# Attention across the four batch rows: per-token products by elementwise weighing, or by TensorE with block-diagonal weights

## What was changed

The stage keeps its chunks and its two-head steps, now 8 to a chunk. Scores of all 16 heads of a chunk share one PSUM bank, so that there is one softmax per chunk. The tokens of a chunk lie in 4 groups of 32 tokens by 4 rows, 128 in all. The weights are turned on TensorE (`turn_p`), VectorE makes of them, for each step, block-diagonal matrices of 128 keys by 128 queries by a product with an identity over the 32 tokens (`expand`, 128x1024), and TensorE multiplies v with them (`value`: 4 groups by 2 heads, each head in its own half of the columns); ScalarE moves the result out with v's bias (`lift`). `spread`, `weigh` and GpSimd's `add` are gone; v is projected with tokens on the partitions. The layer norm is cut in two (`measure`, `norm`), and GpSimd makes the inverse root between them by a power and one Newton step. xT is laid out by chunks; its readers in the two neighbouring stages follow. GpSimd's fill of q_stack writes float32 words of twice the width and comes in ahead of the last chunk's root.

```diff
+        xT_flat = xT[:].rearrange("p u n -> p (u n)")
+        xT_tiles = xT_flat.rearrange("p (c u n) -> p c u n", c=QT, u=B)
+        xT_groups = xT_flat.rearrange("p (r u m) -> p r u m", u=B, m=32)
...
-            units = 2 * QT
...
+            def pair(n):
+                return divmod(n, 8)
+
+            last = 8 * QT
+            for b in range(-13, last + 6):
+                f = b + 10
+                if b % 8 == 7 and 0 <= b + 1 < last:
+                    put("turn_p", (b + 1) // 8)
+                if 0 <= b < last:
+                    put("expand", *pair(b))
+                if b % 8 == 6 and 0 <= b + 2 < last:
+                    put("shift", (b + 2) // 8)
+                    put("exp", (b + 2) // 8)
+                if 0 <= f + 1 < last:
+                    put("product", *pair(f + 1))
+                if 0 <= b - 1 < last:
+                    put("value", *pair(b - 1))
+                    put("lift", *pair(b - 1))
+                if 0 <= f + 3 < last:
+                    put("q", *pair(f + 3))
+                    put("k", *pair(f + 3))
+                if 0 <= b + 4 < last:
+                    put("v", *pair(b + 4))
+                if 0 <= b - 3 < last:
+                    put("out", *pair(b - 3))
+                if 0 <= f < last:
+                    put("score", *pair(f))
+                if b % 8 == 6 and 0 <= b + 2 < last:
+                    put("share", (b + 2) // 8)
+                if b >= 10 and b % 8 in (2, 3, 4, 5):
+                    put(("outT", "turn", "measure", "norm")[b % 8 - 2], b // 8 - 1)
+                if b >= 13 and b % 8 == 5:
+                    put("back", b // 8 - 1)
             return order
...
+            own_keys = [half_of[:].rearrange("p s t d -> p (s t d)")[:, a:a + 1024] for half_of in (yt, hres) for a in (0, 1024)]
...
-                        if task in ("q", "k", "v"):
-                            j = 4 * (i % 2) + item[2]
+                        task, c = item[0:2]
+                        if task in ("q", "k"):
                             out, full = bank_e(*item)
-                            at = "qkv".index(task) * LP + j * P
-                            c = i // 2
-                            nc.tensor.matmul(out, in_w[:, at:at + P], xT[:, :, c * P:(c + 1) * P], start=True,
+                            at = "qk".index(task) * LP + item[2] * P
+                            nc.tensor.matmul(out, in_w[:, at:at + P], xT_flat[:, c * S:(c + 1) * S], start=True,
                                              stop=True).then_inc(full, 1)
+                        elif task == "v":
+                            part, g = divmod(item[2], G3)
+                            out, full = bank_e(*item)
+                            at = 2 * LP + part * 512
+                            nc.tensor.matmul(out, xT_flat[:, (c * G3 + g) * P:(c * G3 + g + 1) * P], in_w[:, at:at + 512],
+                                             start=True, stop=True).then_inc(full, 1)
                         elif task == "score":
-                            n, j = 4 * i + item[2], item[2]
+                            n, j = 8 * c + item[2], item[2]
                             if j == 0:
-                                since(pe, shifted, i)
+                                since(pe, shifted, c)
                             pe.wait_ge(multiplied, n + 1)
                             for s in range(B):
                                 last = nc.tensor.matmul(psA[32 * s:32 * s + 32, :], sum_heads[:, 32 * j:32 * j + 32],
-                                                        products[n % 2][:, s, :, :], start=j == 0, stop=j == 3,
-                                                        tile_position=(0, 32 * s))
+                                                        products[n % 2][:, s],
+                                                        start=j == 0, stop=j == 7, tile_position=(0, 32 * s))
                             last.then_inc(scored, 1)
-                        elif task == "spread":
...
+                        elif task == "turn_p":
+                            pe.wait_ge(shared, c + 1)
+                            since(pe, expanded, 8 * (c - 1))
+                            turn(pe, psM[:, c % 2, :], p3[:, c % 2, :].rearrange("p (g n) -> p g n", g=G3))\
+                                .then_inc(turned_p, 1)
+                        elif task == "value":
+                            n, j = 8 * c + item[2], item[2]
+                            pe.wait_ge(expanded, n + 1)
+                            wait_freed(pe, "v", c, G3 * (j // 4) + G3 - 1)
+                            since(pe, lifted, n - 1)
+                            weights = own_keys[n % 4].rearrange("p (h g n) -> p h g n", h=2, g=G3)
+                            for g in range(G3):
+                                for h in range(2):
+                                    at = (2 * j + h) * LD
+                                    last = nc.tensor.matmul(psM[LD * h:LD * h + LD, 2 + n % 2, g * P:(g + 1) * P],
+                                                            v3[:, g, at:at + LD], weights[:, h, g, :], start=True,
+                                                            stop=True, tile_position=(0, LD * h))
+                            last.then_inc(valued, 1)
                         elif task == "out":
-                            n, j = 4 * i + item[2], 4 * (i % 2) + item[2]
-                            pe.wait_ge(added, n + 1)
+                            n, j = 8 * c + item[2], item[2]
+                            pe.wait_ge(lifted, n + 1)
                             if j == 0:
-                                since(pe, out_taken, i // 2)
+                                since(pe, out_taken, c)
                             nc.tensor.matmul(psB[:, :], out_w[:, j, :], summed[n % 3], start=j == 0, stop=j == 7)\
                                 .then_inc(projected, 1)
...
-                        if task in ("q", "k", "v"):
-                            n, j = 4 * (i - 2) + item[2], 4 * (i % 2) + item[2]
+                        task, c = item[0:2]
+                        if task in ("q", "k"):
+                            j = item[2]
                             src, free = wait_full(act, *item)
-                            if i >= 2:
...
+                            since(act, multiplied, 8 * (c - 1) + j + 1)
+                            nc.scalar.activation({"q": q3, "k": k3}[task][:, j].rearrange("p s (g m) -> p g s m", g=G3),
+                                                 src.rearrange("p (g s m) -> p g s m", g=G3, s=B), ACT.Identity, bias=col(f"l3_b{task}", j, j + 1)).then_inc(free, 1)
+                        elif task == "v":
+                            part, g = divmod(item[2], G3)
+                            src, free = wait_full(act, *item)
+                            since(act, valued, 8 * (c - 1) + 4 * part + 4)
+                            nc.scalar.copy(v3[:, g, part * 512:(part + 1) * 512], src).then_inc(free, 1)
                         elif task == "exp":
-                            act.wait_ge(shifted, i + 1)
-                            nc.scalar.activation(p3[:, i % 2], p3[:, i % 2], ACT.Exp, scale=LD ** -0.5).then_inc(exped, 1)
+                            act.wait_ge(shifted, c + 1)
+                            nc.scalar.activation(p3[:, c % 2], p3[:, c % 2], ACT.Exp, scale=LD ** -0.5).then_inc(exped, 1)
+                        elif task == "lift":
+                            n, j = 8 * c + item[2], item[2]
+                            act.wait_ge(valued, n + 1)
+                            since(act, projected, n - 2)
+                            nc.scalar.activation(summed[n % 3], psM[:, 2 + n % 2, :], ACT.Identity,
+                                                 bias=col("l3_bv", j, j + 1)).then_inc(lifted, 1)
                         elif task == "outT":
-                            act.wait_ge(projected, 8 * (i + 1))
-                            if i:
-                                wait_full(act, "turn", i - 1)
-                            nc.scalar.activation(outT3, psB[:, :], ACT.Identity, bias=col("l3_bo")).then_inc(out_taken, 1)
+                            act.wait_ge(projected, 8 * (c + 1))
+                            if c:
+                                wait_full(act, "turn", c - 1)
+                            nc.scalar.activation(outT3.rearrange("p (s g m) -> p g s m", s=B, g=G3),
+                                                 psB[:, :].rearrange("p (g s m) -> p g s m", s=B, g=G3), ACT.Identity,
+                                                 bias=col("l3_bo")).then_inc(out_taken, 1)
                         elif task == "back":
                             src, free = wait_full(act, *item)
-                            nc.scalar.copy(xT[:, :, i * P:(i + 1) * P], src.rearrange("p (s n) -> p s n", s=B))\
+                            nc.scalar.copy(xT_flat[:, c * S:(c + 1) * S], src)\
                                 .then_inc(free, 1)
...
```

(119 more changed lines are left out.)

54 lines of the change are left out of this document (18 added, 36 removed).

## The program it belongs to

```python
def _L3_attn_ref(src, in_proj_weight, in_proj_bias, out_proj_weight, out_proj_bias):
    import jax, jax.numpy as jnp
    import numpy as np
    S, B, F = (256, 2, 128)
    H, D = (16, 64)
    P = H * D
    s, b, f = src.shape
    h, d = (H, D)
    qkv = jnp.einsum('sbf,pf->sbp', src, in_proj_weight) + in_proj_bias
    q, k, v = jnp.split(qkv, 3, axis=-1)

    def to_heads(x):
        return jnp.swapaxes(x.reshape(s, b * h, d), 0, 1)
    q = to_heads(q) / np.sqrt(d)
    k = to_heads(k)
    v = to_heads(v)
    attn = jnp.einsum('nsd,ntd->nst', q, k)
    attn = jax.nn.softmax(attn, axis=-1)
    out = jnp.einsum('nst,ntd->nsd', attn, v)
    out = jnp.swapaxes(out, 0, 1).reshape(s * b, h * d)
    out = out @ out_proj_weight.T + out_proj_bias
    return out.reshape(s, b, f)
...
x = _layernorm(x + _L3_attn_ref(x, L3_attn_in_proj_weight, ...), axis=-1)
```

## Where the time went without the edit

| | before |
|---|---|
| time, median of 3 runs | 2604.16 us (2599.05 to 2606.44) |
| profiled execution, span | 2618.1 us |
| busy over the span: TensorE, VectorE, ScalarE, GpSimd | 2092.9, 1541.3, 1146.3, 760.6 us |
| stretch 1935 to 2170 us (inside the stage): TensorE, VectorE, ScalarE, GpSimd busy | 185.06, 173.60, 62.05, 147.32 of 235 us |
| granted TensorE clock in that stretch | 0.85 |
| stretch 2170 to 2210 us (end of the stage): granted clock | 0.62 |

### Profiler output for the unedited kernel

How to read it: one execution, slowest core, us unless ns; L and a number is a source line. 1 busy time by engine, 2 the same in 40 slices (tenths; PEclk the granted TensorE clock), 3 DMA queues, 4 the chain that set the end, 5 groups by cost and what they waited for, 6 DMA issues and landing times. The chain is left out here.

```text
span 2618.1 us, 43597 instructions
## 1 busy us (share of the span) xinstructions
PE 2092.9 (80%) x15027; PEld 1041.6 (40%) x15046; DVE 1541.3 (59%) x3259; ACT 1146.3 (44%) x2217; POOL 760.6 (29%) x943
## 2 busy tenths in 40 slices
PE   5799999987899998759999898856778776894373
PEld 1133455443333344635544443436722222342252
DVE  5678666567978733456665554343567775437124
ACT  1377766542377753214655667512332221260131
POOL 4111121124401110432121121134317666114653
PEclk8699999898799998777998999867978886985565
DMA  4400111100201000621110101026700000200354
GB/s 144 178 26 26 37 32 38 28 16 6 56 26 31 15 25 4 208 82 38 38 33 20 27 13 34 14 79 227 271 0 1 1 1 5 53 3 30 107 159 135
DMA packets 135671, 148.45 MB, mean 57 GB/s; under 512 B 29905, under 2 KB 120465, under 8 KB 134174
## 3 DMA queue, kind: packets, MB, share of 16 engines
q1 hardware_dynamic: 97374, 100.77, 12.9%
q10 hardware_dynamic: 30272, 28.79, 3.4%
q0 software_dynamic: 7808, 16.10, 1.8%
HBM read 72.61 MB, written 26.99 MB: 38 GB/s over the span
## 5 line engine op out<-in xcount | busy, mean ns | idle before, releaser
L1546 DVE TENSOR_REDUCE maxima<-psM 128x2 f32<-128x1024 f32 (+4 forms) x640 | 678.4, 1082 | 348.4 <-PE psM L1217 135.6
L1410 ACT ACTIVATE probs<-psE 128x512 f32<-128x512 f32 (+2 forms) x1248 | 698.9, 584 | 398.8 <-PE psE L1240 186.4
L1240 PE MATMUL psE<-q_stack,k_stack 53*128 53x512 bf16 (+3 forms) x1152 | 372.3, 360 | 43.8 <-ACT probs L1410 33.8
L1217 PE MATMUL psM<-k_stack,q_stack 51*128 51x512 bf16 (+3 forms) x1280 | 352.1, 350 | 9.4 <-DVE maxima L1546 6.0
L1694 POOL TENSOR_SCALAR pool_t<-mean_var 128x4 f32<-128x4 f32 x60 | 15.0, 249 | 655.6 <-DVE mean_var L1471 651.9
L1240 PEld LDWEIGHTS psE<-q_stack,k_stack 53*128 53x128 bf16 x1152 | 98.0, 94 | 244.2 <-ACT probs L1410 158.1
L2245 POOL DMA_INDIRECT by_token<-probs,y_slot x148 | 141.7, 957 | 145.6 <-DVEq L2189 124.9
L1217 PEld LDWEIGHTS psM<-k_stack,q_stack 51*128 51x128 bf16 x1280 | 101.7, 97 | 164.6 <-issue 88.0
L2021 ACT COPY probs<-psE 128x128 f32<-128x128 f32 x148 | 39.2, 265 | 286.3 <-PE psE L1950 95.0
L1147 PE MATMUL psM<-masks_bf,ident_bf 64*128 64x128 bf16 (+2 forms) x832 | 154.6, 268 | 5.0 <-DMA k_stack<-k_parts 4.9
L1260 PE MATMUL psB<-probs,values 128*32 128x256 f32 (+3 forms) x1728 | 155.6, 432 | 1.4 <-ACT probs L1410 0.9
(11 more groups left out here) (475 smaller groups left out, 3844.0 us busy)
## 6 DMA issues: line engine op xcount, KB each, us to landing
q_stack<-q_parts SPq DMA_DIRECT2D x432, 64.0 KB
values<-experts_dram SPq DMA_DIRECT2D x40, 514.0 KB
values<-experts_dram SPq DMA_DIRECT2D x79, 128.5 KB, 2.1
k_stack<-k_parts SPq DMA_DIRECT2D x156, 64.0 KB
hid<-experts_dram SPq DMA_DIRECT2D x15, 514.0 KB
work<-experts_dram SPq DMA_DIRECT2D x15, 514.0 KB
sorted<-hid ACTq DMA_DIRECT2D x7, 1024.0 KB, 10.7
c_values<-sorted ACTq DMA_DIRECT2D x78, 65.0 KB
```

The lines of the kernel that those rows point to most:

```text
L1217: out, len(heads), keys, lo, max_mask(c, t), lambda i, to, start, stop: nc.tensor.matmul(to, q_stack[lo:lo + R_MAX, job.a % Q_SLOTS, pair_ ...
L1240: lambda h, to, start, stop: nc.tensor.matmul(to, ks[lo:lo + R_END, pairs[h], k * P:k * P + c.kn], q_stack[lo:lo + R_END, job.a % Q_SLOTS, ...
L1410: nc.scalar.activation(probs[0:c.kn, m % 2, heads[0]:heads[-1] + 1, q0:S], psE[0:c.kn, n % 2, 0:len(heads) * (S - q0)].rearrange("p (h q) ...
L1546: nc.vector.tensor_reduce(top, psM[:, at:at + len(banks), 0:per * keys].rearrange("p b (h k) -> p b h k", h=per), AX_X, ALU.max, negate=Tr ...
```

## A guess before measuring

TensorE was to set the pace: a step of 5.9 - 1.1 + 2.0 = 6.8 us, 32 steps 217 us, plus 15, 8 and 14 makes 254 us, 48 less. Expected time 2556 us, between 2532 and 2584.

## Timing with the edit

New time over old: 0.9684, so faster.

| | before | after |
|---|---|---|
| time, median of 4 runs | 2601.61 us (2598.94 to 2606.44) | 2511.59 us (2506.12 to 2530.58) |
| ratio after / before | | 0.9684, 95% interval 0.9633 to 0.9736 |
| span of the profiled execution | 2618.1 us | 2504.3 us (time of that run: 2506.12) |
| the stage, from the first q to the last copy into xT | 1911.0 to 2213.2: 302 us | 1911.3 to 2130.5: 219 us |

The change takes 90 us off the median, 83 of which the two traces show in the stage itself. The spans differ by more, 114 us, and the other 31 lie behind the stage, almost all in the expert loop at the end of the program: over 120 us of that loop the granted clock was 0.66 in the profiled run before and 0.84 in the one after.

A forecast was written before the change was run, and what follows sets the result against it.

The forecast's parts named there:

- TensorE sets the pace after the change: Changed stage: VectorE needs some 4.4 us a step, so TensorE paces it at 6.8 us a step.
- so I take 2.0: Value product on TensorE, 16 records a step: 3.2 us in sequence, 1.6 fully overlapped, taken as 2.0.
- the 254 us forecast for the stage: Whole changed stage: 217 us for 32 steps plus 15, 8 and 14 us; 48 us less than before.
- The price of 0.2 us a record: Cost of one small matmul record of the value product, taken as 94.2 / 476 = 0.2 us.
- the ring: Old stage: weighing and spread wait for each other, GpSimd's additions lengthen VectorE's turns; 9.4 us a step against 5.89 undisturbed.
- what stands beside the steps: Changed stage: 15 us lower clock, 8 four softmaxes TensorE waits out, 14 last chunk's projection, norm and turn.
- the place of the root: Layer norm's root: claimed to matter only in the 14 us tail of the last chunk.

## Looking back

### Why the forecast had the side and missed the size

**The main cause.** The stage went from 302 to 219 us because TensorE no longer takes turns with VectorE: its idle time in the stage fell from 75 to 20 us, and its granted clock rose from 0.82 to 0.96. Half of the gain lay in one place of the old list, the start of each unit of four steps, where TensorE's spread of the weights stood behind the whole step before: with a unit's first spread moved one step earlier and nothing else changed, the old kernel's stage fell by 41 us, to 261. GpSimd's additions of the four keys were worth 17 us when they alone were left out of the old kernel, some 10 of them at the stage's end, and 18 on top of the earlier spread (243 with both). The last 24 us, from 243 to 219, belong to the new form. With the earlier spread and no additions TensorE still waited 26 us for VectorE's weighing and product, a unit with a norm taking 28.0 us and most without one 23.7 to 24.9; after the change it waits for neither. Three things differ there: VectorE's busy time is 143 us instead of 200, there are four softmaxes instead of eight, and the products run eleven steps ahead of the expansion instead of eight ahead of the weighing. Which of the three carries most of the 24 us was not tried.

**Right: TensorE sets the pace after the change.** It was busy 199 of 219 us, and when the value product was made 0.49 us longer (the two heads in turn), the stage grew by 13 us of a possible 15.

**The step that failed: "so I take 2.0" for the value product.** The forecast took 2.0 us a step for it, between 1.6 with both column halves overlapped and 3.2 one record behind another, at 0.2 us a record. Its 16 records take 1.02 us to their successor, 0.98 less. Over 32 steps that is 31 us, which covers nearly all of the gap between the 254 us forecast for the stage and the 219 measured. The price of 0.2 us a record was a mean over the expert stages, and those run in part at a low clock. Here are records of that group in the kernel before, each with its successor, the first pair at a granted clock of 0.96 (1083 to 1093 us), the second at 0.66 (2500 to 2520 us):

```profile
1083.80 1.06 PE L1960 MATMUL psM<-probs,values 128*128 128x128 f32 x8
1084.69 1.06 PE L1975 MATMUL psB<-work,probs 128*128 128x128 f32 x8
...
2503.10 0.63 PE L1960 MATMUL psM<-probs,values 128*128 128x128 f32 x2
2503.53 0.64 PE L1975 MATMUL psA<-values,probs 128*128 128x128 f32 x2
```

At the higher clock eight records make way after 0.89 us, 0.11 each; at the lower two take 0.43, 0.2 each. At 0.11 the forecast's bounds would have been 1.8 us one behind another and 0.9 overlapped, around the measured 1.02. The better neighbour was in the same stage: four scores overlap, eight records of 512 columns in 1.06 us, that is 8 x 512 / 4 = 1024 columns; 16 records of 128 columns over two halves are 16 x 128 / 2 = 1024 columns too, and so are two records of a plain projection, 1.02 us. A sum by columns would have given 1.0. With the heads in turn, so that neighbours share a half, the burst took 1.58 us: less than 2.0 even then, so the price was off as well as the overlap. The Trainium skill, TensorEngine Tiling (Array Packing), section Tiling Modes, says that an array split into 128x64 makes two tiles that load weights and multiply independently; the 1.09 against 1.58 us agree.

**Half right: the ring.** The forecast named the weighing and the spread, each waiting for the other, and GpSimd's additions behind them. The ring was there, but in a unit's later steps it cost little: in one unit without a norm (scores from 1990.28 to 2022.11 us in the kernel before) the steps took 8.0, 5.9, 4.8 and, into the next unit, 13.1 us, with the additions in place. It closed mainly at the unit's start, where the list put the spread too late, and to a smaller part around the norms. That was read over: the trace showed a step of 5.89 us and a mean of 9.4, and the forecast did not ask in which steps the excess lay.

**Right in sum, by luck: what stands beside the steps.** The forecast gave 15 us to the lower clock, 8 to waits for softmaxes and 14 to the tail, 37 in all; the stage is 219 - 32 x 5.84 = 32 us above its steps. The parts do not match. TensorE's waits for softmaxes came to 3.9 us. The low clock cost about 6, an estimate from the 45 us that TensorE was busy in the first 29 us and the last 30 us of the stage, at granted clocks of 0.91, 0.83 and 0.77. From the last projection's end to the last copy it took 9 us. Within the rest sits a wait that was not foreseen: GpSimd's fill of q_stack starts as soon as the third root is done and lies over the third norm on VectorE, in the changed kernel (timeline: start, us, engine, line; VectorE, GpSimd, TensorE):

```profile
2105.30 6.00 DVE L2513 TENSOR_SCALAR xt<-xt,mean_var,roots 128x128 f32<-128x128 f32 x4 [1.54 <-POOLq L2541]
2105.44 5.22 POOL L2525 MEMSET q_stack<- 128x6144 f32 x1 [0.22 <-POOL roots L2539]
2111.42 1.11 PE L957 MATMUL psE<-pack,xt 128*128 128x128 f32 x4 [6.65 <-DVEq L2516]
```

The norm takes 6.00 us where the last one takes 1.12, and TensorE waits 6.65 us for its turn.

**Right: the place of the root is of no account.** With the root back on VectorE, by four Newton steps, the changed kernel took 2512.84 us, a ratio to before of 0.9701 (0.9651 to 0.9751) against the change's 0.9684, and its stage 218.6 us. The norm did cost in the old list, where a unit with one took 39.6 us and one without 31.9; in the new list it makes no difference where the root is made.

**Outside the stage.** Of the 90 us between the medians about 7 are not in the stage, and the unchanged kernel's own median was 2590.27 and 2598.20 us when it ran beside the experiments, against 2601.61 here. The expert loop at the end ran at a clock of 0.66 to 0.80 in runs of the old list and 0.81 to 0.84 in runs of the new one; no part of the 7 us is put down to the change.

### What to carry to other kernels

When a stage's mean step is far longer than its undisturbed step, list the steps one by one before naming a cause: here most of the excess sat in every fourth step, and moving one item of the list by one step gave half of what the rebuilt attention gave. Price a burst of tiled matmuls by columns streamed over tiles, from a burst in the same stage at the same clock, not by a mean per record over stages at another clock. Where neighbours shared a tile that sum was too high here (2048 columns, 2.0 us, against 1.58 measured).

### What the runs showed of the hardware that was not expected

Sixteen float32 records of 64-column weights and 128 columns cost 1.09 us with neighbours in alternating halves and 1.58 us with neighbours in the same half, a factor of 1.45.

A fill by GpSimd, which reads nothing, lay over a VectorE tensor_scalar of 128x128 and made four of them last 6.00 us instead of 1.12; one of the four lasted 5.43 us, about as long as the fill. The kernel before had the same at its end: the last norm's tensor_scalar of 128x4 began within a fill of 10.34 us and lasted 4.20 us, to the fill's end.

Between VectorE's products (L2425), with both inputs in SBUF, and GpSimd's additions it was the one that began later that grew. Two pairs from the kernel before:

```profile
2078.12 2.28 DVE L2425 TENSOR_TENSOR hid<-q_stack,values 128x2048 f32<-128x2048 f32 x1
2078.28 4.33 POOL L2473 TENSOR_TENSOR hres<-hres 128x1024 f32<-128x1024 f32 x1
...
2088.98 2.35 POOL L2473 TENSOR_TENSOR yt<-yt 128x1024 f32<-128x1024 f32 x1 [5.02 <-DVE yt L2452]
2090.25 3.22 DVE L2425 TENSOR_TENSOR work<-q_stack,values 128x2048 f32<-128x2048 f32 x1
```

A product that began while an addition ran lasted 3.2 us instead of 2.29; one that began 0.16 us ahead of an addition kept its 2.28, and the addition lasted 4.33 us instead of 2.35. The weighing, with one input in PSUM, stayed at 2.29 us beside the additions. The Trainium skill, SBUF — State Buffer, section Who interferes with whom, says that a VectorE instruction with at most one input in SBUF, outside the modes that use two ports, does not contend with GpSimd, and that one with two inputs there does with GpSimd's reads; product and weighing agree with both halves of it.
